# Cross-attention and a block-quantized feed-forward: block maxima in spare PSUM columns, one weight chunk per tile, four feed-forward tiles prepared in attention

## What was changed

Chunks 2 to 7 come one per attention tile, in tiles 0 to 5, and chunk 1's maxima ahead of the loop. Their maxima lie in unused columns of PSUM banks 3 and 7, and TensorE waits, before it writes that bank again, until VectorE has read them. The late queries come in tiles 0 and 1. Feed-forward tiles 0 to 3 are normalized in attention tiles 3 to 6 and quantized in tiles 4 to 7, all on GpSimd from the maxima on; the transposes of tiles 0 and 1 stand in attention tiles 5 and 6. The high part of the projection weight is copied inside tile 0, not ahead of it. In the prologue the rows of tiles 4 to 7 and the first bias are loaded ahead of the value weight and the feed-forward biases, and their moments and normalization come earlier on VectorE. The layer-norm constants are made for pairs of tiles.

```diff
-        Q_AT = {1: (0, 1), 2: (2, 3)}
-        WQ_AT = {1: (2,), 2: (3, 4), 3: (5,), 4: (6,), 5: (7,)}
-        NORM_AT = {4: (0,), 5: (1,)}
-        PREP_AT = {6: (0, 1), 7: (2,)}
+        Q_AT = {0: (0, 1), 1: (2, 3)}
+        WQ_AT = {0: 2, 1: 3, 2: 4, 3: 5, 4: 6, 5: 7}
+        NORM_AT = {3: 0, 4: 1, 5: 2, 6: 3}
+        PREP_AT = {4: 0, 5: 1, 6: 2, 7: 3}
+        T3_AT = {5: 0, 6: 1}
...
+            for t in range(QT, TILES):
+                load_x(t)
             load_weight(wv_raw, wv, wv_loaded)
+            load_bias(0)
...
-            load_bias(2)
             for c in range(WCHUNKS):
...
-                if c + 3 < TILES:
-                    load_bias(c + 3)
+                if c + 2 < TILES:
+                    load_bias(c + 2)
...
             def quantize_x(t):
-                if t < DVE_X:
-                    pool.wait_ge(x_sum, t + 1)
-                else:
...
+                rows = by_block(xn2[:, t % 2, :], XB)
+                pool.wait_ge(x_mag, t + 1)
+                nc.gpsimd.tensor_tensor(rows, rows, spread(xmag[:, t % 2, :], XB, BLOCK), ALU.add).then_inc(x_sum, 1)
...
-            act.wait_ge(wp_loaded, 16)
-            nc.scalar.copy(wp_hi[:], wp_raw).then_inc(wp_hi_ready, 1)
             for t in range(TILES):
...
                 if more:
                     exponentials(t + 1, 0, 2)
+                if t == 0:
+                    act.wait_ge(wp_loaded, 16)
+                    nc.scalar.copy(wp_hi[:], wp_raw).then_inc(wp_hi_ready, 1)
+                    exponentials(t + 1, 2, 1)
...
+            def w_maxima(c):
+                return ham[:] if c == 0 else bank[W_START_BANK if c == 1 else W_BANK][:, w_columns]
...
             lower_wq(0)
+            moments1(QT // 2)
             lower_wq(1)
+            moments1(QT // 2 + 1)
...
+            weight_maxima(1, 0)
+            weight_maxima(1, 1)
+            scale_weights(1)
             for t in range(TILES):
...
                 elif t + 1 < TILES:
+                    if t - 1 in WQ_AT:
+                        pe.wait_ge(wchunk_mag, WQ_AT[t - 1] + 1)
+                    if t - 1 in PREP_AT:
+                        pe.wait_ge(x_mag, PREP_AT[t - 1] + 1)
                     scores(t + 1, 1)
...
-                    pe.wait_ge(xq_t_ready, 1)
-                    start_hidden(0)
+                    pe.wait_ge(xq_t_ready, 2)
+                    pe.wait_ge(x_mag, LAST_EARLY)
+                    start_hidden(0, (0, 1))
...
-                start_hidden(t)
+                start_hidden(t, (0,) if t <= 2 else (0, 1))
...
+                if t <= 2:
+                    start_hidden(t, (1,))
```

More of the change, by code:

```diff
@@ L122, in xattn_ffn @@
         neg_half = sb("neg_half", [P, 2], F32)
-        neg_one = sb("neg_one", [P, 1], F32)
+        neg_one = sb("neg_one", [P, 2], F32)
         table_probe = sb("table_probe", [P, 1], F32)
@@ L134, in xattn_ffn @@
         nmr2 = sb("nmr2", [P, TILES], F32)
-        xam = sb("xam", [P, 2, XB], F32)
-        xex = sb("xex", [P, 2, XB], I32)
+        xam = sb("xam", [P, XB], F32)
         xmag = sb("xmag", [P, 2, XB], F32)
         ham = sb("ham", [P, NB], F32)
-        hexp = ham[:].bitcast(I32)
         hmag = sb("hmag", [P, 2, NB], F32)
@@ L172, in xattn_ffn @@
         U_PAIRS, AM_BANK = ((0, 1), (2, 3), (6, 7)), 5
-        T3_BANKS, D_BANKS, T4_BANKS = (0,) + (4,) * (TILES - 1), (4,) * (TILES - 2) + (2, 4), (3, 0)
+        D_BANKS, T4_BANKS = (4,) * (TILES - 2) + (2, 4), (3, 0)
+        T3_BANKS = (0, 0) + (4,) * (TILES - 2)
+        W_BANK, W_START_BANK = 3, 7
+        w_columns = slice(GK, GK + NB)
+        xam_early = bank[W_BANK][:, GK + NB:GK + NB + XB]
         ham_late = bank[AM_BANK][:, 0:NB]
@@ L207, in xattn_ffn @@
         xn2_ready, x_amax, x_exp, x_mag = sem("xn2_ready"), sem("x_amax"), sem("x_exp"), sem("x_mag")
-        x_sum_pool = sem("x_sum_pool")
         x_sum, xq_ready, t3_done, xq_t_ready = sem("x_sum"), sem("xq_ready"), sem("t3_done"), sem("xq_t_ready")
@@ L214, in xattn_ffn @@
         d_done, y_ready, y_stored = sem("d_done"), sem("y_ready"), sem("y_stored")
-        Q_AT = {1: (0, 1), 2: (2, 3)}
-        WQ_AT = {1: (2,), 2: (3, 4), 3: (5,), 4: (6,), 5: (7,)}
-        NORM_AT = {4: (0,), 5: (1,)}
-        PREP_AT = {6: (0, 1), 7: (2,)}
+        Q_AT = {0: (0, 1), 1: (2, 3)}
[3 more added lines that the diff above has]
+        T3_AT = {5: 0, 6: 1}
         WARM_UP = (48, 44, 20)
-        DVE_X, AM_FIRST = 3, 2
+        LAST_EARLY, AM_FIRST = 3, 2
         def u_pair(t, hf):
@@ L314, in _ @@
             load_b(b_proj, B_OUT, 1)
-            for t in range(QT, TILES):
-                load_x(t)
-            load_bias(0)
             load_chunk(0, 0)
@@ L405, in split_b, with rstd2 @@
                 nc.gpsimd.tensor_tensor(b_terms[:, 2, :], b_rest, b_terms[:, 1, :], ALU.subtract).then_inc(b_lo_ready, 1)
[L407 to L415, removed]
+            def rstd2(pair):
+                col = slice(2 * pair, 2 * pair + 2)
+                pool.wait_ge(ln2_moments, 2 * pair + 2)
+                nc.gpsimd.tensor_tensor(ve2[:, col], mv2[:, col, 1], eps[:], ALU.add).then_inc(ln2_ve, 1)
+                nc.gpsimd.tensor_tensor(nm2[:, col], mv2[:, col, 0], neg_one[:], ALU.mult)
+                pool.wait_ge(ln2_ve, pair + 1)
+                nc.gpsimd.tensor_tensor(rs2[:, col], ve2[:, col], neg_half[:], ALU.pow).then_inc(ln2_rstd, 1)
+                pool.wait_ge(ln2_rstd, pair + 1)
                 nc.gpsimd.tensor_tensor(nmr2[:, col], nm2[:, col], rs2[:, col], ALU.mult).then_inc(ln2_scales, 1)
             def quantize_x(t):
-                if t < DVE_X:
-                    pool.wait_ge(x_sum, t + 1)
-                else:
[L422 to L425, removed]
+                rows = by_block(xn2[:, t % 2, :], XB)
+                pool.wait_ge(x_mag, t + 1)
+                nc.gpsimd.tensor_tensor(rows, rows, spread(xmag[:, t % 2, :], XB, BLOCK), ALU.add).then_inc(x_sum, 1)
+                pool.wait_ge(x_sum, t + 1)
                 at_least(pool, t3_done, t - 1)
@@ L441, in _ @@
                 nc.gpsimd.memset(pick[side * HD:side * HD + 3, side, :], 1.0).then_inc(ones_ready, 1)
-            split_b()
+            pool.wait_ge(ones_ready, 3)
             rstd1(2)
             rstd1(3)
+            split_b()
             place_values()
@@ L451, in _ @@
             for t in range(TILES):
[L452 to L457, removed]
+                if t >= 3 and t % 2:
+                    rstd2((t - 3) // 2)
+                if t in PREP_AT:
+                    quantize_x(PREP_AT[t])
+                if t in WQ_AT:
+                    quantize_weights(WQ_AT[t])
             def quantize_hidden(t, hf):
@@ L474, in _ @@
                 quantize_hidden(t - 1, 1)
-                if t <= 2:
-                    rstd2(TILES - 3 + t)
-                if t + 2 < TILES:
+                if t == 1:
+                    rstd2(TILES // 2 - 1)
+                if 2 <= t < TILES - 2:
                     quantize_x(t + 2)
@@ L517, in normalize2 @@
             def normalize2(t):
-                act.wait_ge(ln2_scales, t + 1)
+                act.wait_ge(ln2_scales, t // 2 + 1)
                 at_least(act, xq_ready, t - 1)
@@ L589, in _ @@
                     exponentials(t + 1, 0, 2)
+                if t == 0:
+                    act.wait_ge(wp_loaded, 16)
+                    nc.scalar.copy(wp_hi[:], wp_raw).then_inc(wp_hi_ready, 1)
+                    exponentials(t + 1, 2, 1)
                 for g in Q_AT.get(t, ()):
                     evacuate_q(1, g, g % 2)
-                if last:
-                    evacuate_xq(1)
                 if t == 0:
                     evacuate_o(t)
-                if more:
+                if more and t > 0:
                     exponentials(t + 1, 2, 1)
[L598 to L601, removed]
+                if t in T3_AT:
+                    evacuate_xq(T3_AT[t])
+                if t in NORM_AT and t < TILES - 3:
+                    normalize2(NORM_AT[t])
                 if t >= 1:
@@ L605, in _ @@
                     exponentials(t + 1, 3, 1)
-                if t == TILES - 2:
-                    normalize2(2)
+                if t in NORM_AT and t >= TILES - 3:
+                    normalize2(NORM_AT[t])
             for t in range(1, TILES):
-                if t + 2 < TILES:
+                if 2 <= t < TILES - 2:
                     normalize2(t + 2)
@@ L702, in weight_maxima @@
                 dve.wait_ge(wchunk_loaded[c % 2][hf], 16 * (c // 2 + 1))
-                nc.vector.tensor_reduce(ham[:, hf * (NB // 2):(hf + 1) * (NB // 2)], by_block(hid[:, c % 2, half], NB // 2),
+                if c == 1:
+                    dve.wait_ge(xn_lo_ready, TILES)
+                nc.vector.tensor_reduce(w_maxima(c)[:, hf * (NB // 2):(hf + 1) * (NB // 2)],
+                                        by_block(hid[:, c % 2, half], NB // 2),
                                         AX_X, ALU.max, apply_absolute_value=True).then_inc(wchunk_amax, 1)
```

(94 more changed lines are left out.)

## The program it belongs to

```python
def block_quant(v, m_bits, bk):            # m_bits 3, bk 32
    vb = v.reshape(*lead, K // bk, bk)
    amax = jnp.max(jnp.abs(vb), axis=-1, keepdims=True)
    e = jnp.floor(jnp.log2(jnp.maximum(amax, tiny)))
    scale = jnp.exp2(e - m_bits)
    q = jnp.round(vb / scale) * scale
...
def lowprec_linear(x, w, b, m_bits, bk):
    return jnp.einsum('bsk,nk->bsn', block_quant(x, ...), block_quant(w, ...)) + b
...
# x (4, 2048, 512); context (4, 77, 512); bias (4, 16, 2048, 77)
attn = softmax(q k^T / sqrt(32) + bias)    # 16 heads of 32, q from layernorm(x) @ wq.T
x = x + (attn v) @ wp.T + proj_b
h = gelu(lowprec_linear(layernorm(x), w_fc, b_fc, 3, 32))      # 512 -> 2048
x = x + lowprec_linear(h, w_proj, b_proj, 3, 32)               # 2048 -> 512
```

## Where the time went without the edit

| what | value |
|---|---|
| time, median of 3 runs | 210.72 us (210.56 to 211.56) |
| the profiled execution | 211.1 us, span 209.4 us on its slowest core |
| busy in the span | TensorE 185.0 us (88%), VectorE 160.1, GpSimd 135.9, ScalarE 97.8 |
| TensorE busy, 80 to 110 us | 8.83, 9.93 and 9.76 of each 10 us |
| TensorE busy, 40 to 50 and 140 to 150 us | 6.26 (granted clock 0.67) and 5.80 (0.79) of 10 us |
| chain that ended last, by engine | PE 31%, DVE 24%, POOL 18%, issue 17% |

### Profiler output for the unedited kernel

How to read it: one execution, slowest core, us unless ns; L and a number is a source line. 1 busy time by engine, 2 the same in 40 slices (tenths; PEclk the granted TensorE clock), 3 DMA queues, 4 the chain that set the end, 5 groups by cost and what they waited for, 6 DMA issues and landing times.

```text
span 209.4 us, 4069 instructions; the slowest of 8 cores (206.7 to 209.4 us)
## 1 busy us (share of the span) xinstructions
PE 185.0 (88%) x1096; PEld 129.8 (62%) x1096; DVE 160.1 (76%) x273; ACT 97.8 (47%) x245; POOL 135.9 (65%) x148
## 2 busy tenths in 40 slices
PE   5689999687799997999999589991999999999993
PEld 5679667677788976988888346760344343444451
DVE  2775599957663989999999956698888888887841
ACT  2226227684534825758687268243335253152130
POOL 6450254996949169999999918337498687646330
PEclk9999999965899999999999969999599999999999
DMA  7799999179596965799962400022223752393521
GB/s 140 223 308 324 304 300 289 35 224 272 141 213 182 204 159 131 178 233 265 263 132 50 86 15 2 3 52 50 52 50 70 60 124 50 100 109 96 150 77 73
DMA packets 42375, 30.30 MB, mean 145 GB/s; under 512 B 33535, under 2 KB 34675, under 8 KB 42355
## 3 DMA queue, kind: packets, MB, share of 16 engines
q1 hardware_dynamic: 42163, 29.98, 58.7%
q0 software_dynamic: 192, 0.08, 0.1%
HBM read 19.91 MB, written 2.12 MB: 105 GB/s over the span
## 4 chain that ended last, share of the span: by engine, by line
PE 31%; DVE 24%; POOL 18%; issue 17%; ACT 4%; DMA 3%; DVEq 1%; SPq 1%; POOLq 0%; ACTq 0%
POOL hid L390 9%; PE psum L1020 7%; PE psum L995 5%; POOL hq L393 4%; DVE psum L755 3%; DMA x_all<-x 3%; PE psum L950 3%; DVE hid L772 2%; POOL hq L468 2%; DVE ham L703 2%; PE psum L907 2%; PE psum L914 2%; PE psum L939 2%; PE psum L910 2%; DVE ham L755 2%
## 5 line engine op out<-in xcount | busy, mean ns | idle before, releaser
L390 POOL TENSOR_TENSOR hid<-hid,hmag 128x1024 f32<-128x1024 f32 x16 | 30.7, 1917 | 13.6 <-DVE hmag L713 13.6
L468 POOL TENSOR_TENSOR hq<-hid,hmag 128x512 bf16<-128x512 f32 x24 | 24.7, 1049 | 21.8 <-DVE hid L772 21.8
L501 ACT ACTIVATE prob<-prob,nmx 128x77 f32<-128x77 f32 x128 | 34.2, 350 | 2.1 <-DVE nmx L673 2.1
L995 PE MATMUL psum<-wfc_t,xn 128*128 128x512 bf16 x128 | 34.0, 414 | 0.0
L531 ACT ACTIVATE psum<-psum 128x512 f32<-128x512 f32 x32 | 18.6, 584 | 32.3 <-PE psum L995 32.3
L393 POOL TENSOR_TENSOR hq<-hid,hmag 128x1024 bf16<-128x1024 f32 x16 | 30.7, 1919 | 2.3
L1020 PE MATMUL psum<-wpj_t,prob 128*128 128x512 bf16 x128 | 29.1, 379 | 0.0
L950 PE MATMUL psum<-pairs 124*128 124x66 f32 (+1 forms) x160 | 21.7, 280 | 1.9 <-ACT pairs L509 1.9
L950 PEld LDWEIGHTS psum<-pairs 124*128 124x128 f32 x160 | 20.7, 202 | 2.8 <-issue 2.4
L995 PEld LDWEIGHTS psum<-wfc_t,xn 128*128 128x128 bf16 x128 | 12.5, 105 | 15.7 <-issue 5.8
L1020 PEld LDWEIGHTS psum<-wpj_t,prob 128*128 128x128 bf16 x128 | 12.5, 98 | 14.8
(11 more groups left out here) (114 smaller groups left out, 359.6 us busy)
## 6 DMA issues: line engine op xcount, KB each, us to landing
bias_in<-bias SPq DMA_DIRECT2D x8, 616.0 KB, 6.2
hid<-w_fc SPq DMA_DIRECT2D x8, 512.0 KB, 9.5
hid<-w_proj SPq DMA_DIRECT2D x8, 512.0 KB, 5.3
x_all<-x SPq DMA_DIRECT2D x8, 256.0 KB, 7.6
out<-x_all SPq DMA_DIRECT2D x8, 256.0 KB, 2.3
wfc_t<-wk SPq DMA_DIRECT2D x1, 1024.0 KB, 9.7
wpj_t<-wq SPq DMA_DIRECT2D x2, 512.0 KB, 12.4
wfc_t<-wv SPq DMA_DIRECT2D x1, 1024.0 KB, 14.4
```

The costliest lines, as they stand in the source:

```text
L390: nc.gpsimd.tensor_tensor(w, w, magic, ALU.add).then_inc(wchunk_sum, 1)
L468: nc.gpsimd.tensor_tensor(by_block(hq[:, t % 2, part], XB), by_block(hid_slot[t % 3][:, part], XB), spread(hmag[:, t % 2, k * XB:(k + 1) * ...
L501: last = nc.scalar.activation(part, part, ACT.Exp, bias=nmx[:, t % 2, h:h + 1])
L995: last = nc.tensor.matmul(u_bank(t, k), xq_t[:, t % 2, c, :], wfc_t[:, k * WCH:(k + 1) * WCH, c, :], start=False, stop=c == DC - 1)
```

## A guess before measuring

TensorE was taken to bound attention between 80 and 110 us and to stand at three places. The sum was 210.7 - 3.0 - 3.0 - 2.0 + 2.0 = 204.7 us; predicted 204.5 us, range 199.5 to 210.0 us.

## On the chip

The edit saved 2.6% of the run time.

The changed kernel is faster: its ratio to the kernel before is 0.9738 (95% interval 0.968 to 0.9797); its runs took 205.3 and 205.9 us against 210.6 to 211.7 us. Some executions of these kernels run with a lower clock on part of the chip; those runs, and in the traces those cores, are left out of every comparison. The profiled execution took 205.9 us, with a span of 204.1 us on its slowest core.

A forecast was written before the change was run, and what follows sets the result against it.

The forecast's parts named there:

- The ramp, 3.0 us: TensorE's stop at 142 to 147 us: the 4.20 us wait on VectorE's hidden sums shrinks 2 us, the half-speed clock 1 us.
- this wait goes: 3.0 us: End of attention, at 120.95 us: TensorE's 3.04 us wait for GpSimd to quantize the first feed-forward rows disappears, gaining 3.0 us.
- The prologue, 2.0 us: Ahead of tile 0: ScalarE no longer waits 2.07 us and copies 1.90 us, tiles 4 to 7's rows arrive sooner; 2 us.
- The late copy of the projection weight: Copy about 8 us later delays GpSimd's subtraction and chunk 1; chunk 3 loads late, tile 2 may hold TensorE: 2 us lost.
- The rival: Attention: load, maxima and GpSimd take 20.4 us per two tiles against TensorE's 17.7; about 213 us; slower by over 0.5%: 0.14.
- tied the clock to the long stops: Behind the 4.20 us wait on VectorE's hidden sums the clock ran at half speed; 1 us of that goes.

## Afterwards

### Why the prediction was right, and which of its terms were not

The prediction was right: 204.5 us, range 199.5 to 210.0, faster; measured 205.3 and 205.9 us, ratio 0.9738 (0.968 to 0.9797).

The main cause: in the kernel before, TensorE stopped for 4.2 us ahead of feed-forward tile 2 (tiles are counted from 0), waiting for VectorE's sums, and then ran that tile at a granted clock of 0.56. VectorE had come late, because in the last attention tile its sums stood behind the output's residual, and the preparation of tile 3's rows stood behind them. The change puts the sums first and prepares those rows earlier. From feed-forward tile 1 to 7 TensorE then takes 52.1 us instead of 55.15. With the order of that ramp put back in the changed kernel (sums, preparation, start of the hidden product) and its attention kept, the ratio was 0.9997: the whole gain in time was gone. That run isn't the old ramp exactly: it also had a stop of 1.8 us for GpSimd, which comes from constants made for pairs of tiles and which the kernel before did not have. Put back singly, the order of the sums cost 1.0 us at the median core (the median span of all cores) and the preparation 2.4 us, the latter by a wait of TensorE for GpSimd of 3.4 us that has in part the same origin.

A part of the 4.2 us was neither order nor preparation on VectorE. Just ahead of the awaited sums two small VectorE instructions, which take 0.18 us elsewhere, took 0.52 and 1.08 us, each until the GpSimd instruction beside it had ended; GpSimd was quantizing tile 3's rows. The kernel before, VectorE and then GpSimd, slowest core (all eight show it):

```profile
143.28 0.52 DVE L761 TENSOR_SCALAR ham<-ham 128x32 int32<-128x32 int32 x1
143.97 1.08 DVE L766 TENSOR_SCALAR hmag<-ham 128x32 f32<-128x32 f32 x1 [0.17 <-DVE ham L761]
```

```profile
142.71 1.05 POOL L424 TENSOR_TENSOR xn<-xn,xmag 128x512 f32<-128x512 f32 x1
143.97 1.05 POOL L427 TENSOR_TENSOR xn<-xn,xmag 128x512 bf16<-128x512 f32 x1 [0.20 <-POOL xn L424]
```

That is 1.24 us of the stop. With the old order put back, GpSimd came later, both instructions took 0.18 us, and the stop was 2.96 us, just 1.24 us shorter. The changed kernel's new stop of 2.4 us, one tile later, holds one such case (1.02 us instead of 0.18).

- *The ramp, 3.0 us (2 us of the wait and 1 us of slow clock).* Right in the engine that was waited for and in size, 3.05 us. But the old stop went whole, and a new wait of 2.4 us for VectorE came one tile later, which the prediction did not have and which is already in that number; nor did it name the order of the sums or the 1.24 us above. That the balance met the number counted was in part luck. The clock fell again behind the new wait on six of the eight cores; on the two where it didn't, the stretch took 50.8 us.
- *"With a chunk per tile from tile 0, and tile 0's rows quantized in front of chunk 6, this wait goes: 3.0 us."* This is the step that failed. The wait of TensorE for GpSimd at the end of attention did go, but from tile 2 to the first hidden product TensorE gained only 0.4 us. The preparation of the first rows, about 1.2 us of VectorE per tile, moved into attention tiles 4 and 5, which carry a weight chunk already, and VectorE became the pace: tiles 3 to 6 follow each other after 10.3 to 10.45 us where the three steps had been 8.9, 9.1 and, with the wait in it, 12.6 us. With VectorE's maxima halved these steps fell to 9.5 to 9.9 us and the feed-forward began 2.9 us sooner. The profile before had the warning: from 80 to 120 us VectorE (the third busy time) was busy 9.25 to 9.60 of each 10 us, as close to its limit as TensorE (the first).

```profile
80.00:90.00 10.00, 8.83 (x60) 7.80 (x60) 9.60 (x15) 6.30 (x21) 9.57 (x6) 1.00 0.78 172
90.00:100.00 10.00, 9.93 (x68) 8.65 (x67) 9.25 (x16) 6.90 (x22) 9.57 (x9) 1.00 1.03 264
100.00:110.00 10.00, 9.76 (x68) 8.56 (x65) 9.36 (x17) 7.48 (x24) 9.52 (x12) 1.00 0.86 193
110.00:120.00 10.00, 7.69 (x50) 6.42 (x49) 9.49 (x15) 5.61 (x21) 9.47 (x10) 1.00 0.32 62
```

- What the removal of that wait did bring, and the prediction left out, is 1.1 us in attention tile 7, from 12.4 to 11.3 us: before, the 3.0 us stop was followed by a granted clock of 0.79; five waits of at most 1.0 us each left it at 1.00. Some 0.2 us of the 1.1 are four transposes that moved into the attention tile before.
- *The prologue, 2.0 us.* Mis-sized: the first products came 0.9 us sooner.
- *The late copy of the projection weight, charged with 2.0 us in tile 2.* Mis-sized too. GpSimd did stand 6.9 us for it and VectorE 3.3 us for the next chunk's loads, but TensorE had no such wait in tile 2. It lost 1.0 us in tile 0, where it waits for chunk 1's constants. By the end of tile 2 prologue and copy together stand at 0.2 us gained, and the sum of the two terms, zero, was right by cancelling.
- The rival, a cycle of load, maxima and GpSimd that paces attention, did not come about: loads took 8.4 and 5.4 us, VectorE waited for none of them from 76 to 121 us, and its own work set the pace.
- Together the two parts brought more than the single runs add up to. The attention without the new ramp gave a ratio of 0.9997, two parts of the ramp alone in the kernel before 0.9879 (0.9804 to 0.9954), all together 0.9716 to 0.9738. In the second of these the stop at the end of attention and a lower clock after it (0.79 to 0.95 by core) remained, and the last attention tile took 13.6 to 16.6 us. That the parts need each other is not shown, as the first run had the 1.8 us stop for GpSimd in it.
- The prediction tied the clock to the long stops. That agrees with the Trainium skill, "TensorE: Matmul & The Clock Gate", Part 1: "the default state is throttled, and activity releases the throttle." The trace agrees: the eight matmuls of half a hidden tile took 3.59 us after the 4.2 us stop and 1.90 us otherwise, a ratio of 1.9, near the page's 1.2 against 2.4 GHz.

Not settled: with VectorE's order in the last attention tile put back alone, the kernel took 206.9 to 208.4 us, 1 to 4 us more, but the median core lost only 1.0 us; the rest is the slowest core's distance from the median core, 2.3 us instead of 1.2, whose cause stays open. That the divided starts bring nothing was not tried in a run; in the trace the sums they divide on were ready 1.0 us before TensorE would have needed them (137.14 against 138.12 us on core 3).

### What to carry to other kernels

Before you move work to hide a wait, look at the busy time of the engine that gets it in the very stretch where it lands: here one stop of 3.0 us came back as 3.5 us of short waits for an engine that was already busy 94% of the time. It can pay all the same, as a long stop of TensorE costs its length and then the slow clock behind it. Here five stops of at most 1.0 us did not lower the clock, and one of 2.4 us did on six of the eight cores. When a wait is put down to the order of an engine's work, compare the length of each of its instructions with the same line elsewhere: 1.24 us of the 4.20 us here were two instructions held up beside GpSimd. Two parts that each clear one of two stops in a row may show little singly, so test them together as well as apart.

### What the runs showed of the hardware that was not expected

The instruction that turns 32 or 64 block maxima into constants took long at some places while the maxima lay in SBUF, the same places on all eight cores, and never with the maxima in PSUM. Line, instruction and count: min/median/max ns, first and last start, shapes; the kernel before and the changed one, slowest cores.

```profile
L713 DVE TENSOR_SCALAR hmag<-ham x8: 195/196/1700, 35.7 to 109.3; 128x64 f32<-128x64 f32 x8
L766 DVE TENSOR_SCALAR hmag<-ham x4: 181/183/1079, 133.1 to 149.7; 128x32 f32<-128x32 f32 x4
L766 DVE TENSOR_SCALAR hmag<-psum x12: 191/192/192, 154.1 to 198.4; 128x32 f32<-128x32 f32 x12
```

```profile
L718 DVE TENSOR_SCALAR hmag<-psum x7: 224/225/225, 45.4 to 113.5; 128x64 f32<-128x64 f32 x7
L767 DVE TENSOR_SCALAR hmag<-ham x4: 180/181/1019, 130.4 to 145.0; 128x32 f32<-128x32 f32 x4
L767 DVE TENSOR_SCALAR hmag<-psum x12: 191/192/192, 150.3 to 192.8; 128x32 f32<-128x32 f32 x12
```

With PSUM inputs the longest is 1 ns off the median, at a price of about 30 ns for 64 maxima; from SBUF one of 8 took 1.70 us, and one of 4 took 1.08 us before and 1.02 us after. Every long case, on all cores of both traces, started while a GpSimd tensor operation was in flight and ended 0.04 to 0.05 us after it. The Trainium skill, "SBUF — State Buffer", Terms, says that VectorE and GpSimd share a pair of SBUF ports and that the loser "fully blocks"; the long cases agree with that, as each ended with the GpSimd operation beside it (these take 1.05 and 1.92 us). The output lies in SBUF in both forms. Over all cores of both traces, 48 of these instructions with their maxima in SBUF started beside a GpSimd operation and 24 of them were long; with the maxima in PSUM 150 did and none was. That the place of the input decides fits these counts, but no run tried it by itself, and why the other 24 were not held stays open.
